# Gated cross-attention block: the keys-by-queries scores as three fp32r products of rounded and rest parts, in place of one float32 product

**Profile.** The page is one execution under the profiler, slowest core; times in us unless marked ns, Lnnn a source line. Parts: engine busy times, 40 slices in busy tenths (PEclk is TensorE's granted clock), DMA queues, the critical chain, the costliest instruction groups (busy, mean ns, idle before and its releaser), DMA issues.

```text
span 227.0 us, 3679 instructions
## 1 busy us (share of the span) xinstructions
PE 189.2 (83%) x1272; PEld 102.2 (45%) x1272; DVE 154.9 (68%) x373; ACT 114.5 (50%) x187; POOL 82.8 (36%) x78
## 2 busy tenths in 40 slices
PE   0774769588999989999999999999999988895941
PEld 0342543143456445644555455536553633453810
DVE  2376889468648984997499759765955592438374
ACT  3033314362771385177727772767276646635462
POOL 0518221271253227122582267206620441042470
PEclk9999667889999999999999999999999999999695
DMA  6879700010001000000040004000200020020025
GB/s 202 249 217 361 179 2 0 3 46 0 3 1 46 3 0 0 0 4 0 3 139 0 3 1 139 6 0 0 95 0 0 0 95 0 0 95 0 7 88 185
DMA packets 11938, 12.33 MB, mean 54 GB/s; under 512 B 1168, under 2 KB 10640, under 8 KB 11920
## 3 DMA queue, kind: packets, MB, share of 16 engines
q1 hardware_dynamic: 11920, 12.10, 17.3%
HBM read 7.90 MB, written 4.19 MB: 53 GB/s over the span
## 4 chain that ended last, share of the span: by engine, by line
PE 60%; DVE 17%; issue 9%; ACT 9%; DMA 2%; POOL 1%; SPq 0%; ACTq 0%; DVEq 0%
PE rear_ps L982 10%; PE pv_ps L942 9%; PE score L924 7%; PE front_ps L869 4%; PE front_ps L858 4%; DVE negmax L651 4%; PE score L922 3%; PE rear_ps L970 3%; PE score L895 3%; PE score L845 3%; PE rear_ps L1002 3%; ACT probs L410 2%; PE score L901 2%; DMA ctxT<-in_ctx_t_dram 2%; PE score L1018 2%
## 5 line engine op out<-in xcount | busy, mean ns | idle before, releaser
L651 DVE TENSOR_REDUCE negmax<-score 128x16 f32<-128x1024 f32 x32 | 38.6, 1217 | 4.6 <-PE score L901 4.6
L410 ACT ACTIVATE probs<-score 128x1024 f32<-128x1024 f32 x32 | 31.8, 1023 | 15.4 <-PE score L927 15.4
L942 PE MATMUL pv_ps<-probs,v_blk 128*32 128x512 f32 x128 | 33.1, 603 | 0.5 <-ACT probs L410 0.5
L948 PE MATMUL den_ps<-probs,cf 128*32 128x512 f32 x128 | 33.1, 603 | 0.0
L360 POOL TENSOR_TENSOR x_all<-x_all,gated_y 128x512 f32<-128x512 f32 x14 | 17.7, 1288 | 31.9 <-ACT gated_y L488 31.9
L982 PE MATMUL rear_ps<-wo,att 128*128 128x256 f32 x112 | 27.9, 392 | 0.0
L322 POOL TENSOR_SCALAR mbias<-mask_ti 128x512 bf16<-128x512 int32 x8 | 15.5, 1943 | 31.2 <-PE score L927 29.6
L327 POOL TENSOR_SCALAR vare<-mv 128x4 f32<-128x4 f32 x15 | 3.9, 258 | 59.0 <-DVE mv L618 59.0
L639 DVE TENSOR_TENSOR z_lo<-front_ps,z_hi 128x512 fp32r<-128x512 f32 x16 | 11.0, 688 | 19.1 <-ACT z_hi L400 19.0
L614 DVE BATCH_NORM_STATS2 stats<-x_all 128x6 f32<-128x256 f32 x60 | 20.9, 410 | 4.3 <-DMA x_all<-in_x_dram 4.3
L982 PEld LDWEIGHTS rear_ps<-wo,att 128*128 128x128 f32 x112 | 20.1, 189 | 5.5 <-DVE att L679 0.8
(11 more groups left out here) (103 smaller groups left out, 344.2 us busy)
## 6 DMA issues: line engine op xcount, KB each, us to landing
out_dram<-x_all SPq DMA_DIRECT2D x7, 512.0 KB, 3.3
x_all<-in_x_dram SPq DMA_DIRECT2D x1, 2560.0 KB, 16.5
mask_ti<-in_mask_t_dram SPq DMA_DIRECT2D x16, 128.0 KB, 4.0
x_all<-in_x_dram SPq DMA_DIRECT2D x3, 512.0 KB, 7.6
ctxT<-in_ctx_t_dram SPq DMA_DIRECT2D x1, 512.0 KB, 5.2
out_dram<-x_all SPq DMA_DIRECT2D x2, 256.0 KB, 2.1
wq<-in_wq_t_dram SPq DMA_DIRECT2D x1, 256.0 KB, 3.8
wo<-in_wo_t_dram SPq DMA_DIRECT2D x1, 256.0 KB, 6.5
```

The source lines that it names most:

```text
L410: nc.scalar.activation(probs[:, 2 * g:2 * g + 2], score[g % 2][:, :].rearrange("p (a s) -> p a s", a=2), ACT.Exp, scale=float(DK) ** -0.5) ...
L651: nc.vector.tensor_reduce(negmax[:, n], score[n % 2][:, :].rearrange("p (h j) -> p h j", h=H), AX_X, ALU.max, negate=True).then_inc(max_do ...
L942: mm(pv_ps[32 * j:32 * j + 32, :], v_blk[p][:, 32 * pair:32 * pair + 32], probs[:, pair], start=True, stop=True)
L948: ins = mm(den_ps[32 * jd:32 * jd + 32, :], den_w[:, m], probs[:, pair], start=(m == 0), stop=(m == 1))
```

**Timings so far.**

- Time, median of three: 229.45 us (228.82 to 230.11)
- The profiled execution's own time: 228.82 us
- Its span from first to last instruction: 227.0 us
- Mean granted clock of TensorE: 0.949

**Reference program.**

```python
def xattn(q, k, v, mask, Wq, bq, Wo, bo):          # q: layernorm(x), k = v: ctx_1024
    qh = split_heads(q @ Wq.T + bq)
    kh = split_heads(k @ Wq.T + bq)
    vh = split_heads(v @ Wq.T + bq)
    scores = einsum('bhqd,bhkd->bhqk', qh, kh) / sqrt(16)
    scores = where(mask == 0, -1e9, scores)
    x = einsum('bhqk,bhkd->bhqd', softmax(scores), vh)
    return merge_heads(x) @ Wo.T + bo

x = x + tanh(g_xattn) * xattn(layernorm(x), ctx_1024, ctx_1024, ...)
x = x + tanh(g_ffn) * ffn(layernorm(x))            # bf16 input, fp8 operands, bf16 result
```

**Patch.** q is now kept for two batches as its rounded part q_hi (written by ScalarE as before) and a new rest q_lo = qf - q_hi, which POOL subtracts; qf itself has one buffer instead of two, q_hi two instead of one. The keys in pairs are split likewise: ScalarE writes k_pairs_hi in fp32r, VectorE computes the rest k_pairs_lo. In scores_by_key the four float32 matmuls become twelve fp32r matmuls, (k hi, q hi), (k lo, q hi), (k hi, q lo), in the same four 32-row tiles and accumulators. POOL does q_low(g, 0) ahead of the second inverse deviation, and q_low(f, 1) at the head of the next iteration; VectorE does key_pairs_low ahead of the first row maximum.

```diff
--- before.py
+++ after.py
@@ -126,10 +126,12 @@
         z = sb("z", [P, TILES, D])
         z_hi = sb("z_hi", [P, HALVES, S], F32R)
         z_lo = sb("z_lo", [P, HALVES, S], F32R)
-        qf = [sb(f"qf{p}", [P, HALVES, S]) for p in range(2)]
-        q_hi = sb("q_hi", [P, HALVES, S], F32R)
+        qf = sb("qf", [P, HALVES, S])
+        q_hi = [sb(f"q_hi{p}", [P, HALVES, S], F32R) for p in range(2)]
+        q_lo = [sb(f"q_lo{p}", [P, HALVES, S], F32R) for p in range(2)]
         k_hi = sb("k_hi", [P, HALVES, HPR, KEYS], F32R)
-        k_pairs = [sb(f"k_pairs{p}", [P, HALVES, 2, KEYS]) for p in range(2)]
+        k_pairs_hi = [sb(f"k_pairs_hi{p}", [P, HALVES, 2, KEYS], F32R) for p in range(2)]
+        k_pairs_lo = [sb(f"k_pairs_lo{p}", [P, HALVES, 2, KEYS], F32R) for p in range(2)]
         v_blk = [sb(f"v_blk{p}", [P, D]) for p in range(2)]
         mbias = [sb(f"mbias{p}", [P, S], BF16) for p in range(2)]
         shift = [sb(f"shift{p}", [P, S], BF16) for p in range(2)]
@@ -169,7 +171,7 @@
 
         last_den = front_ps[:, :]
         last_rden, last_wo = ((score[s][:, 0:S], score[s][:, S:2 * S]) for s in range(2))
-        last_att = qf[0]
+        last_att = qf
         last_ut, last_ffn = (pv_ps[:, :].bitcast(BF16), rear_b), (den_ps[:, :], front_ps[:, :])
         last_u = z[:].bitcast(BF16)[:, :, 0:D]
         last_u8 = sb("last_u8", [P, HALVES, S], FP8)
@@ -209,6 +211,8 @@
         qhi_ready = sem("qhi_ready")
         khi_ready = sem("khi_ready")
         kpairs_ready = sem("kpairs_ready")
+        kplo_ready = sem("kplo_ready")
+        qlo_ready = sem("qlo_ready")
         v_done = sem("v_done")
         vblk_ready = sem("vblk_ready")
         a_done = sem("a_done")
@@ -336,6 +340,12 @@
                 pool.tensor_tensor(k_hi[:], kT[:, :, f, 0].unsqueeze(2).broadcast_to(shape),
                                    own_head.unsqueeze(1).unsqueeze(3).broadcast_to(shape), ALU.mult).then_inc(khi_ready, 1)
 
+            def q_low(f, m):
+                wait(pool, qhi_ready, 2 * f + m + 1)
+                wait(pool, b_done, 4 * f - 4)
+                pool.tensor_tensor(q_lo[f % 2][:, m], qf[:, m], q_hi[f % 2][:, m].bitcast(F32), ALU.subtract).then_inc(
+                    qlo_ready, 1)
+
             def gate_output_bias():
                 pool.wait_ge(w_loaded, 16 * W_LOADS)
                 pool.wait_ge(tanh_ready, 1)
@@ -363,11 +373,15 @@
             mask_bias_by_key(0)
             block_keys(0)
             inverse_deviation(1, mv, vare, rstd, vare_done, rstd_done, mv_done)
+            q_low(0, 0)
+            q_low(0, 1)
             mask_bias_by_key(1)
             gate_output_bias()
             add_output_bias(0)
             for i in range(-1, B):
                 f, g, h, r, t = i + 1, i + 2, i + 3, i - 1, i - 2
+                if i >= 0 and has(f):
+                    q_low(f, 1)
                 if has(h):
                     inverse_deviation(h, mv, vare, rstd, vare_done, rstd_done, mv_done)
                 if has(g):
@@ -380,6 +394,8 @@
                     add_output_bias(f)
                 if has(g):
                     block_keys(g)
+                if has(g):
+                    q_low(g, 0)
                 if has(r):
                     inverse_deviation(r, mv2, vare2, rstd2, vare2_done, rstd2_done, mv2_done)
             output(B - 3, 0)
@@ -401,8 +417,8 @@
 
             def q_high(f, m):
                 wait(act, qf_ready, 2 * f + m + 1)
-                wait(act, a_done, 4 * f)
-                nc.scalar.activation(q_hi[:, m], qf[f % 2][:, m], ACT.Copy).then_inc(qhi_ready, 1)
+                wait(act, b_done, 4 * f - 4)
+                nc.scalar.activation(q_hi[f % 2][:, m], qf[:, m], ACT.Copy).then_inc(qhi_ready, 1)
 
             def exp(c, g):
                 wait(act, b_done, 4 * c + g + 1)
@@ -426,7 +442,7 @@
                     act.wait_ge(kt_ready, 2)
                 wait(act, b_done, 4 * f - 4)
                 for h in range(2):
-                    ins = nc.scalar.activation(k_pairs[f % 2][:, :, h], kT[:, :, f, 0], ACT.Copy,
+                    ins = nc.scalar.activation(k_pairs_hi[f % 2][:, :, h], kT[:, :, f, 0], ACT.Copy,
                                                scale=own_in_pair[:, h:h + 1])
                 ins.then_inc(kpairs_ready, 1)
 
@@ -641,10 +657,17 @@
 
             def q_float(f, m):
                 wait(dve, q_done, 2 * f + m + 1)
-                wait(dve, b_done, 4 * f - 4)
-                wait(dve, qhi_ready, 2 * f - 2)
-                nc.vector.tensor_scalar(qf[f % 2][:, m], front_ps[:, :], bq[:, m:m + 1], None,
+                wait(dve, qlo_ready, 2 * f - 1 + m)
+                nc.vector.tensor_scalar(qf[:, m], front_ps[:, :], bq[:, m:m + 1], None,
                                         ALU.add).then_inc(qf_ready, 1)
+
+            def key_pairs_low(f):
+                wait(dve, kpairs_ready, f + 1)
+                for h in range(2):
+                    ins = nc.vector.scalar_tensor_tensor(k_pairs_lo[f % 2][:, :, h], kT[:, :, f, 0],
+                                                         own_in_pair[:, h:h + 1],
+                                                         k_pairs_hi[f % 2][:, :, h].bitcast(F32), ALU.mult, ALU.subtract)
+                ins.then_inc(kplo_ready, 1)
 
             def row_max(f, n):
                 wait(dve, a_done, 4 * f + n + 1)
@@ -762,6 +785,7 @@
             z_low(1, 1)
             row_max(0, 3)
             split_max(0)
+            key_pairs_low(0)
             first_stats(2)
             prepare_scales()
             q_float(1, 0)
@@ -784,6 +808,7 @@
                     attend(r, 1)
                 if has(g):
                     z_low(g, 0)
+                key_pairs_low(f)
                 row_max(f, 0)
                 if has(r):
                     residual(r, 0)
@@ -898,7 +923,7 @@
                     for g in range(2):
                         rows = slice(64 * g, 64 * (g + 1))
                         dst = score[t % 2][:, g * S + m * 256:g * S + (m + 1) * 256]
-                        ins = mm(dst, q_hi[rows, m, q_cols], k_hi[rows, m].rearrange("p i j -> p (i j)"), start=False,
+                        ins = mm(dst, q_hi[p][rows, m, q_cols], k_hi[rows, m].rearrange("p i j -> p (i j)"), start=False,
                                  stop=(m == 1))
                 ins.then_inc(a_done, 1)
 
@@ -911,7 +936,8 @@
 
             def scores_by_key(c, m):
                 p = c % 2
-                wait(pe, kpairs_ready, c + 1)
+                wait(pe, kplo_ready, c + 1)
+                wait(pe, qlo_ready, 2 * c + 2)
                 wait(pe, shift_ready, c + 1)
                 if m == 1:
                     wait(pe, exp_done, 4 * c + 2)
@@ -920,9 +946,10 @@
                 for j in range(PAIRS_PER_HALF):
                     rows = slice(64 * (j % 2), 64 * (j % 2 + 1))
                     mm(dst[j], key_ident[rows], mbias[p][rows], start=True, stop=False)
-                for j in range(PAIRS_PER_HALF):
-                    mm(dst[j], k_pairs[p][pairs[j], m].rearrange("p h j -> p (h j)"), qf[p][pairs[j], m], start=False,
-                       stop=False)
+                for k, q in ((k_pairs_hi, q_hi), (k_pairs_lo, q_hi), (k_pairs_hi, q_lo)):
+                    for j in range(PAIRS_PER_HALF):
+                        mm(dst[j], k[p][pairs[j], m].rearrange("p h j -> p (h j)"), q[p][pairs[j], m], start=False,
+                           stop=False)
                 for j in range(PAIRS_PER_HALF):
                     ins = mm(dst[j], own_max[pairs[j], m], shift[p][pairs[j]], start=False, stop=True)
                     if j % 2 == 1:
```

**Effect.** Change in run time: +2.4%.

| | before | after |
|---|---|---|
| Time, median of four | 229.56 us (228.82 to 230.11) | 234.74 us (234.32 to 235.56) |
| Ratio of the times, as recorded, 95% interval | | 1.024 (1.021 to 1.028) |
| Span of the profiled execution | 227.0 us | 233.8 us |
| Mean granted clock of TensorE | 0.949 | 0.948 |

The changed kernel is slower by 5.2 us, the difference of the medians. (The median before is of four executions here, the three known before the forecast and one more.) The two profiled executions lie 6.8 us apart, since the one of before is the fastest of its four and the one of after the slowest.

A forecast was written before the change was run, and what follows sets the result against it. The prediction took TensorE as the bound in the steady stretch, busy 21.73 of 22.30 us. It summed 229.45 - 2.9 (products) + 0.2 (subtractions) to about 226.8 us, between 224.6 and 229.3.

The forecast's parts named there:

- TensorE is the bound, and a call saves 0.14 to 0.24 us, taken as 0.21: In scores_by_key, three fp32r rounds replace a 0.96 us float32 group; about fourteen calls shorten the kernel by 2.9 us.
- two small subtractions on VectorE, 0.5 us per batch, beside over 4 us that are free: Two quarter-size subtractions per batch on VectorE, some 0.5 us, fit in over 4 us free per iteration.
- 0.2 us for both kinds of subtraction in the first iterations: Added time of 0.2 us in all for the first iterations, where VectorE paces the row maxima.
- POOL's subtraction of q, 1.3 us each, has room: Two subtractions of q per batch on POOL, some 1.3 us each, fit in over 4 us free per iteration.
- The way to the other side that the forecast named: Matmuls and weight loads don't overlap; VectorE, slowed by POOL's subtractions, delays row maxima: about 232.6 us; slower given 0.11.

**Why the prediction was wrong.**

**The main cause.** The forecast was 226.8 us, faster than before. The kernel takes 234.7 instead of 229.6 us because the small subtraction that VectorE makes for the rest of the keys is held up behind POOL's sum of x_all and the output bias in the first three iterations, right on the path of the row maxima. Moving only POOL's sum to the end of the iteration brought the kernel to 229.6 us (ratio to before 1.003), and moving only VectorE's subtraction behind the maxima to 229.6 us (ratio 1.001; in its profiled execution 3.8 us of the gain lay in the body of the pipeline and 1.7 us in a shorter last stretch, whose cause stays open). In both all pairs of the subtraction took 0.6 us instead of 2.7 us, while every product and every other instruction stayed.

Each batch has one group of bf16 transposes of its row maxima on TensorE. The stretch from the first of these groups to the eighth, the body of the pipeline, gives the account. It took 154.86 us before. With only the three products on TensorE it took 153.05 (1.8 less), with POOL's rest of q as well 154.82 (1.8 more), with the rest of the keys too, but POOL's sum out of its way, 155.75 (0.9 more), and with the sum in its way, which is the change, 161.16 (5.4 more). So the block is most of the loss. Without it the change would still not have been the gain that was forecast: the kernel with the sum moved took 229.6 us, no less than before, since what the products save goes to the two subtractions.

**What the trace shows of the block.** VectorE's pair started at 71.66 us and POOL's sum at 71.70. The first instruction of the pair took 0.34 us; the second took 2.45 us and ended at 74.37, 0.15 us after the sum had ended at 74.22. In the other order, POOL at 50.04 and VectorE at 50.13, the first instruction of the pair took 2.43 us and ended at 52.56, again 0.15 us behind the sum (52.41), and the pair was over at 52.82. So one of VectorE's two instructions each time ended only 0.15 us behind POOL's, while the other took its usual 0.34 us: VectorE stood until POOL's instruction was over. The Trainium skill, "SBUF — State Buffer", section "Who interferes with whom", says: "A DVE instruction with two SBUF inputs contends with a GpSimd instruction that reads SBUF"; the same page's section "Summary: rules for kernel authors" says that the second of the two to issue is blocked until the first has finished (DVE is VectorE, GpSimd is POOL). By that rule k_pairs_lo, which reads kT and k_pairs_hi, both in SBUF, is such an instruction. The trace agrees with it, by the ends just given: POOL's sum had begun before the instruction of VectorE that stood. Before the change the row maximum, which reads PSUM, stood beside the same sum and took its usual 1.23 us:

```profile
67.09 1.23 DVE L651 TENSOR_REDUCE negmax<-score 128x16 f32<-128x1024 f32 x1
67.12 2.36 POOL L347 TENSOR_TENSOR x_all<-x_all,bo_tg 128x1024 f32<-128x1024 f32 x1
```

So in this place the sum had not lengthened the maxima.

**Why only three iterations.** From iteration 3 on POOL first adds the gated output of an older batch, for which it waits until 119.89 us in iteration 3, while VectorE's pair, begun at 118.44, is over at 119.04:

```profile
119.89 2.51 POOL L370 TENSOR_TENSOR x_all<-x_all,gated_y 128x512 f32<-128x512 f32 x2 [1.49 <-ACT gated_y L504]
122.35 2.38 POOL L357 TENSOR_TENSOR x_all<-x_all,bo_tg 128x1024 f32<-128x1024 f32 x1
```

Before that there is no such batch, and the sum starts right behind the mask bias, beside the pair. The forecast read one steady iteration and carried its spare time to all of them.

**Step: TensorE is the bound, and a call saves 0.14 to 0.24 us, taken as 0.21.** Right in kind, the 0.21 us too high: the float32 product group went from 0.96 to 0.80 us, and the steady iteration from 22.34 to 22.04 us, 0.15 us per call. The weight loads of the twelve matmuls do not add up to a loss: from product to product the starts lie 0.33 and 0.24 us apart, and the shift group follows after 0.23 us. With only the products changed the kernel took 224.5 us, 4.9 us less than before; 1.8 us of that lie from the first transpose of the maxima to the eighth, against 2.9 us in the forecast; the rest lies at the beginning and the end, where the granted clock differs between executions.

**Step: two small subtractions on VectorE, 0.5 us per batch, beside over 4 us that are free.** This is the step that failed. The length was near (0.60 us undisturbed). But free time per iteration says nothing about the place: in iteration 0 the row maxima wait behind the pair and TensorE waits for the maxima, 2.34 us at one mask product that had no wait before, and there the pair took 2.7 us. In all, the stretch from the first transpose of the maxima to the fourth grew by 6.1 to 6.3 us with this piece. The sum of the forecast had 0.2 us for both kinds of subtraction in the first iterations; that is the term that was mis-sized.

**Step: POOL's subtraction of q, 1.3 us each, has room.** This failed too, by less. The length was right (1.29 us), but the room holds only in the steady part. There the subtraction holds up VectorE's second normalisation (four instructions, 1.37 us before and 2.16 us after), at no cost in the period: it is 22.04 us with the change and 22.03 us with only the products. A row of before, then two of after:

```profile
128.02 1.37 DVE L692 TENSOR_SCALAR u<-x_all,mv,rstd 128x256 bf16<-128x256 f32 x4
```

```profile
113.19 1.27 POOL L346 TENSOR_TENSOR q_lo<-qf,q_hi 128x512 fp32r<-128x512 f32 x1 [1.07 <-ACT q_hi L421]
113.42 2.16 DVE L715 TENSOR_SCALAR u<-x_all,mv,rstd 128x256 bf16<-128x256 f32 x4
```

In the weight preparation, where VectorE sets the pace, it does cost. Here are two steps of VectorE in the timeline after, with POOL's instructions beside them, and then the same two with only the products changed:

```profile
34.55 1.04 POOL L340 TENSOR_TENSOR k_hi<-kT,cf 128x512 fp32r<-128x512 f32 x1
34.82 1.05 DVE L612 TENSOR_SCALAR att<-wf,sc 128x512 f32<-128x512 bf16 x1
...
35.65 1.37 POOL L346 TENSOR_TENSOR q_lo<-qf,q_hi 128x512 fp32r<-128x512 f32 x1
35.91 1.40 DVE L614 TENSOR_SCALAR att<-att 128x512 f32<-128x512 f32 x1
```

```profile
33.88 0.48 DVE L610 TENSOR_SCALAR att<-wf,sc 128x512 f32<-128x512 bf16 x1
34.40 0.43 DVE L612 TENSOR_SCALAR att<-att 128x512 f32<-128x512 f32 x1
```

Each of the slow steps ended 0.28 or 0.29 us behind POOL's instruction. Only the second stands beside the subtraction of q, and it grew from 0.43 to 1.40 us. The first stands beside k_hi, which POOL makes in every kernel, and still took 0.95 us with the rest of q left out. Leaving the rest of q out brought the changed kernel to a ratio to before of 1.017 instead of 1.024, and shortened the stretch from the first transpose of the maxima to the fourth by 1.6 us.

**The way to the other side that the forecast named** was that the loads of the twelve matmuls don't overlap and that POOL's subtractions of q delay the row maxima, 232.6 us. The first didn't happen (0.80 us for the three rounds, not more than 0.96). The second had the right pair of engines and the wrong instruction: the delay of the maxima came from a sum that POOL had always done there, and from the new operand pattern on VectorE.

**What stays open.** The start and the last 40 us vary between the profiled executions: the first transpose came at 28.96 to 31.96 us, and the last stretch took 39.7 to 41.7 us, the shorter ones at the higher granted clock. With a spare copy of the keys' subtraction added to the kernel before, the stretch from the first transpose to the fourth grew by 5.7 us and the median time by only 2.7 us; the shorter start and end of the profiled execution make up the difference there, and their cause stays open. Whether the lighter kernel with only the products gets the higher clock by its own doing, which all four of its executions suggest, wasn't tested. Of the 2.1 us that the kernel with POOL's sum moved still loses between the first transpose and the fourth, the products give back 0.6, the rest of q costs 1.7 and the undisturbed subtraction of the keys 1.0 (68.57 - 67.61), all of the last before the second transpose. The 2.6 us of the kernel with VectorE's subtraction moved were not taken apart further.

**What to carry to other kernels.**

When work is added to VectorE or POOL, ask what the other of the two is doing at that moment, in the first iterations too and not only in a steady one. Here a pair of VectorE instructions with two operands in SBUF took 0.6 us alone and 2.7 us beside a POOL sum of 2.4 us. An order of POOL that was harmless beside reads of PSUM can become the critical wait when VectorE gets a new instruction with other operands. A share of free time of an engine doesn't price a piece of work; the stretch where TensorE waits for that engine does.

**What the runs showed of the hardware.**

Three fp32r products of 512 columns in four 32-row tiles took 0.80 us for twelve matmuls, the rounds 0.33, 0.24 and 0.23 us from start to start, although every matmul brings its own weights; the float32 product in the same tiles took 0.96 us. POOL's sum, too, grew when it came second: 2.52 us where VectorE had started 0.04 us earlier, 2.37 us where POOL had started first. That is 0.15 us more, while VectorE's first instruction still had 0.30 us to run. Instructions of VectorE with one tensor operand in SBUF were lengthened beside POOL as well: a step of the weight preparation took 0.43 us alone and 1.40 us beside a subtraction of 1.37 us on POOL.
